# Second cross-attention of a decoder: exponential two slots behind its scores, four buffers of shifted scores

## What was changed

The exponential of unit n-2, not n-1, is taken in slot n, and the transposition of the probabilities and their copy out of PSUM are of unit n-3, not n-2. `shifted` and `top` get four buffers, one for each t, so that VectorE starts unit n when the exponential of unit n-4 is done. What follows in a sequence moves by one slot on TensorE, ScalarE and VectorE (values, transposition back, output projection, reciprocal and division, the sum with x, the copies `oS` and `oT`). The projections of the next group (`prepare`, `copy_prep`, `low_halves`) stay in their slots, so that on TensorE those at t = 1 and t = 3 now share a slot with products with V. No operation is added or taken away but at the ends of the phase.

```diff
--- before.py
+++ after.py
@@ -777,8 +777,8 @@
         Q = [sb(f"Q{u}", [128, QUADS, GT], F16) for u in range(2)]
         K = [sb(f"K{u}", [128, QUADS, QR, K4], F16) for u in range(2)]
         V = [sb(f"V{u}", [S2, GB * HEADS16, 32]) for u in range(2)]
-        top = [sb(f"top{i}", [S, QR]) for i in range(2)]
-        shifted = [sb(f"shifted{i}", [S, QR, S2]) for i in range(2)]
+        top = [sb(f"top{i}", [S, QR]) for i in range(QUADS)]
+        shifted = [sb(f"shifted{i}", [S, QR, S2]) for i in range(QUADS)]
         P = [sb(f"P{t}", [S, QR, S2]) for t in range(QUADS)]
         PT = [sb(f"PT{t}", [S2, GT]) for t in range(QUADS)]
         oS = sb("oS", [128, QUADS, S])
@@ -900,10 +900,9 @@
                     m = G * GB + b
                     for t in range(QUADS):
                         if there(G) and has(G) and t in POOLED:
-                            i = t % 2
                             pool.wait_ge(top_done, m * QUADS + t + 1)
-                            nc.gpsimd.tensor_tensor(shifted[i][:, :, :], shifted[i][:, :, :],
-                                                    top[i][:, :].unsqueeze(2).to_broadcast([S, QR, S2]), ALU.subtract).then_inc(pool_sub, 1)
+                            nc.gpsimd.tensor_tensor(shifted[t][:, :, :], shifted[t][:, :, :],
+                                                    top[t][:, :].unsqueeze(2).to_broadcast([S, QR, S2]), ALU.subtract).then_inc(pool_sub, 1)
                         if t == 0 and there(G) and has(G):
                             G1, b1 = (G, b + 1) if b + 1 < GB else (G + 1, 0)
                             if has(G1) and (not isinstance(m, int) or m >= 1):
@@ -997,22 +996,22 @@
                             scores(m + (t + 1) // QUADS, G, w, b + (t + 1) // QUADS, (t + 1) % QUADS)
                         elif has(G) and has(g):
                             scores(m + 1, g, u, 0, 0)
-                        if unit(n - 2):
-                            turn_probabilities(n - 2, (t - 2) % QUADS)
-                        if t in (0, 2):
+                        if unit(n - 3):
+                            turn_probabilities(n - 3, (t - 3) % QUADS)
+                        if t in (1, 3):
                             G1, w1, b1 = back(G, w, b, 1)
                             if seq(G1 * GB + b1):
-                                for q in ((0, 1) if t == 0 else (2, 3)):
+                                for q in ((0, 1) if t == 1 else (2, 3)):
                                     values(G1 * GB + b1, G1, w1, b1, q)
-                        if t == 0 and seq(m - 2):
+                        if t == 1 and seq(m - 2):
                             pe.wait_ge(os_copied, m - 1)
                             for i in range(QUADS):
                                 last = nc.tensor.transpose(pO[b % 2][:, i, :], oS[:, i, :], ident[:, :])
                             last.then_inc(back_done, 1)
-                        if t == 0 and seq(m - 3):
+                        if t == 1 and seq(m - 3):
                             pe.wait_ge(ot_copied, m - 2)
                             nc.tensor.matmul(pF[1], oT[:, :], wo[:, :], start=True, stop=True).then_inc(f_ready, 1)
-                        if t == 2 and seq(m - 2):
+                        if t == 3 and seq(m - 2):
                             pe.wait_ge(on_done, m - 1)
                             if seq(m - 3):
                                 pe.wait_ge(summed, m - 2)
@@ -1053,27 +1052,27 @@
                     for t in range(QUADS):
                         n = m * QUADS + t
                         if there(G):
-                            if t == 3 and seq(m - 1):
-                                act.wait_ge(pv_done, m * QUADS)
-                                if seq(m - 2):
-                                    act.wait_ge(back_done, m - 1)
-                                nc.scalar.activation(oS[:, :, :], pO[(b + 1) % 2][:, :, :], ACT.Copy).then_inc(os_copied, 1)
-                            if t == 3 and seq(m - 2):
-                                act.wait_ge(ot_ready, m - 1)
+                            if t == 0 and seq(m - 2):
+                                act.wait_ge(pv_done, (m - 1) * QUADS)
                                 if seq(m - 3):
-                                    act.wait_ge(f_ready, m - 2)
+                                    act.wait_ge(back_done, m - 2)
+                                nc.scalar.activation(oS[:, :, :], pO[b % 2][:, :, :], ACT.Copy).then_inc(os_copied, 1)
+                            if t == 0 and seq(m - 3):
+                                act.wait_ge(ot_ready, m - 2)
+                                if seq(m - 4):
+                                    act.wait_ge(f_ready, m - 3)
                                 nc.scalar.activation(oT[:, :], pF[0], ACT.Copy).then_inc(ot_copied, 1)
-                            if unit(n - 1):
-                                q, (m1, t1) = (t - 1) % QUADS, ((m, t - 1) if t else (m - 1, QUADS - 1))
+                            if unit(n - 2):
+                                q, (m1, t1) = (t - 2) % QUADS, ((m, t - 2) if t >= 2 else (m - 1, t + 2))
                                 act.wait_ge(*sub_wait(m1, t1))
-                                if there(n - 1 - QUADS):
-                                    act.wait_ge(pt_ready, n - QUADS)
-                                nc.scalar.activation(P[q][:, :, :], shifted[q % 2][:, :, :], ACT.Exp).then_inc(exp_done, 1)
-                            if unit(n - 2):
-                                q = (t - 2) % QUADS
-                                act.wait_ge(pt_ready, n - 1)
                                 if there(n - 2 - QUADS):
-                                    act.wait_ge(pv_done, n - 1 - QUADS)
+                                    act.wait_ge(pt_ready, n - 1 - QUADS)
+                                nc.scalar.activation(P[q][:, :, :], shifted[q][:, :, :], ACT.Exp).then_inc(exp_done, 1)
+                            if unit(n - 3):
+                                q = (t - 3) % QUADS
+                                act.wait_ge(pt_ready, n - 2)
+                                if there(n - 3 - QUADS):
+                                    act.wait_ge(pv_done, n - 2 - QUADS)
                                 nc.scalar.activation(PT[q][:, :], pT[q % 2][0:S2, :], ACT.Copy).then_inc(pt_copied, 1)
                         if has(g):
                             copy_prep(g, u, b, t)
@@ -1098,26 +1097,26 @@
                     for t in range(QUADS):
                         n, i = m * QUADS + t, t % 2
                         if there(G) and has(G):
-                            wide = top[i][:, :].unsqueeze(2).to_broadcast([S, QR, S2])
+                            wide = top[t][:, :].unsqueeze(2).to_broadcast([S, QR, S2])
                             dve.wait_ge(s_ready, n + 1)
-                            if there(n - 2):
-                                dve.wait_ge(exp_done, n - 1)
+                            if there(n - QUADS):
+                                dve.wait_ge(exp_done, n - QUADS + 1)
                             if modes[t] == "pe":
-                                nc.vector.tensor_reduce(top[i][:, :], pS[i][:, :, 0:S2], AX.X, ALU.max).then_inc(top_done, 1)
+                                nc.vector.tensor_reduce(top[t][:, :], pS[i][:, :, 0:S2], AX.X, ALU.max).then_inc(top_done, 1)
                                 dve.wait_ge(top_done, n + 1)
-                                nc.vector.tensor_tensor(shifted[i][:, :, :], pS[i][:, :, 0:S2], wide, ALU.subtract).then_inc(sub_done, 1)
+                                nc.vector.tensor_tensor(shifted[t][:, :, :], pS[i][:, :, 0:S2], wide, ALU.subtract).then_inc(sub_done, 1)
                             else:
                                 if t == 0:
                                     dve.wait_ge(bias_loaded[b % 2], (m - b % 2) * 8 + 16)
-                                nc.vector.tensor_tensor(shifted[i][:, :, :], pS[i][:, :, 0:S2], bias[b % 2][:, QR * t:QR * t + QR, :],
+                                nc.vector.tensor_tensor(shifted[t][:, :, :], pS[i][:, :, 0:S2], bias[b % 2][:, QR * t:QR * t + QR, :],
                                                         ALU.add).then_inc(s_read, 1)
                                 dve.wait_ge(*read_wait(m, t))
-                                nc.vector.tensor_reduce(top[i][:, :], shifted[i][:, :, :], AX.X, ALU.max).then_inc(top_done, 1)
+                                nc.vector.tensor_reduce(top[t][:, :], shifted[t][:, :, :], AX.X, ALU.max).then_inc(top_done, 1)
                                 if modes[t] == "dve":
                                     dve.wait_ge(top_done, n + 1)
-                                    nc.vector.tensor_tensor(shifted[i][:, :, :], shifted[i][:, :, :], wide, ALU.subtract).then_inc(sub_done, 1)
+                                    nc.vector.tensor_tensor(shifted[t][:, :, :], shifted[t][:, :, :], wide, ALU.subtract).then_inc(sub_done, 1)
                         if there(G):
```

(2 more changed lines are left out.)

## What the kernel has to compute

```python
def _L1_xattn_ref(x_q, x_kv, bias, Wq, Wk, Wv, Wo, W1, b1, W2, b2, g1, be1, g2, be2):
    H, D, DK = 16, 128, 8
    B, S, _ = x_q.shape                      # 64, 128
    def split(x):
        return x.reshape(B, -1, H, DK).transpose(0, 2, 1, 3)
    q, k, v = split(x_q @ Wq.T), split(x_kv @ Wk.T), split(x_kv @ Wv.T)
    scores = jnp.einsum('bhqd,bhkd->bhqk', q, k) / math.sqrt(DK) + bias   # bias (64, 16, 128, 77)
    p = jax.nn.softmax(scores, axis=-1)
    o = jnp.einsum('bhqk,bhkd->bhqd', p, v)
    o = o.transpose(0, 2, 1, 3).reshape(B, S, D)
    x = x_q + o @ Wo.T
    ...
```

## The kernel as it stood

| | before |
|---|---|
| time, median of 3 runs | 3853.31 us (3848.95 to 3854.89) |
| the profiled execution: time, span | 3846.43 us, 3844.9 us |
| mean granted TensorE clock, share of full | 0.931 |
| busy over the span: TensorE, VectorE, ScalarE, GpSimd | 80%, 72%, 66%, 34% |
| exponentials of this phase (`cross_P<-cross_shifted`) | 256, of 460 ns each |
| idle of ScalarE before them | 79.7 us, of which 47.5 us until a subtraction of GpSimd |
| idle of TensorE before the transposes of `cross_P` | 29.4 us, of which 27.6 us until the exponential |

### Its profile

One profiled execution on the slowest core, in us unless ns is written; L12 is line 12 of the kernel. 1 busy time (PEld: TensorE's weight loads), 2 busy tenths in 40 slices (PEclk: granted clock), 3 DMA queues, 4 the chain that ended last, 5 costly groups with the idle time before them and its releaser, 6 DMA issues. The chain is left out here.

```text
span 3844.9 us, 79689 instructions
## 1 busy us (share of the span) xinstructions
PE 3077.6 (80%) x23892; PEld 2198.6 (57%) x23892; DVE 2760.5 (72%) x7214; ACT 2539.9 (66%) x5664; POOL 1310.0 (34%) x1673
## 2 busy tenths in 40 slices
PE   6749987778996376888685898888787888888788
PEld 3427666447885264666453566666554566666545
DVE  6856665755665665888677888888654788888666
ACT  6737775544664244777575788888654788888755
POOL 0011220574443112333232444444321444444433
PEclk8869997898998697999898999999999899999999
DMA  4122333332223425655312000000011000000021
GB/s 155 54 90 87 94 92 102 103 105 65 63 62 123 135 85 170 180 174 171 111 63 82 14 20 22 19 16 22 27 49 52 17 20 22 19 16 22 17 81 55
DMA packets 170821, 276.49 MB, mean 72 GB/s; under 512 B 26043, under 2 KB 100965, under 8 KB 169957
## 3 DMA queue, kind: packets, MB, share of 16 engines
q1 hardware_dynamic: 133588, 145.28, 12.9%
q0 software_dynamic: 36864, 119.18, 9.2%
q10 hardware_dynamic: 176, 9.58, 0.7%
HBM read 196.43 MB, written 87.11 MB: 74 GB/s over the span
## 5 line engine op out<-in xcount | busy, mean ns | idle before, releaser
L2130 POOL TENSOR_TENSOR window_P<-window_P,window_rec 128x512 f32<-128x512 f32 x256 | 265.8, 1038 | 574.1 <-DVE window_rec L2323 574.1
L2250 ACT ACTIVATE window_P<-window_pS,window_bias,window_rn 128x128 f32<-128x128 f32 x1024 | 371.8, 468 | 5.7 <-DVE window_bias L2356 2.8
L2138 POOL TENSOR_TENSOR window_rot<-window_A,window_B 128x512 f32<-128x512 f32 x256 | 326.0, 1273 | 129.1 <-DVE window_B L2310 129.1
L2189 PE MATMUL window_pS<-window_kTm,window_qT 128*128 128x256 f32 x1024 | 268.5, 385 | 0.0
L2319 DVE TENSOR_REDUCE window_total<-window_P 128x4 f32<-128x512 f32 x256 | 175.5, 686 | 108.6 <-ACT window_P L2250 108.6
L2280 ACT ACTIVATE window_PT<-window_pT 128x512 f32<-128x512 f32 x256 | 139.1, 596 | 171.6 <-PE window_pT L2199 171.6
L1654 DVE SCALAR_TENSOR_TENSOR moe_Hf<-moe_pU,moe_act_g 128x512 f32<-128x512 f32 x208 | 143.3, 689 | 141.2 <-PE moe_pU L1404 85.9
L1513 ACT ACTIVATE moe_act_g<-moe_pG 128x512 f32<-128x512 f32 x208 | 125.7, 604 | 154.4 <-PE moe_pG L1404 107.3
L2189 PEld LDWEIGHTS window_pS<-window_kTm,window_qT 128*128 128x128 f32 x1024 | 199.5, 195 | 36.9 <-issue 1.1
L1338 POOL DMA_INDIRECT expert_rows<-moe_y,moe_xt x144 | 150.9, 1048 | 168.2 <-ACT moe_y L1469 133.0
L741 DVE TENSOR_REDUCE cross_top<-cross_pS 128x4 f32<-128x308 f32 x256 | 121.6, 477 | 118.8 <-PE cross_pS L559 110.8
(11 more groups left out here) (371 smaller groups left out, 9842.8 us busy)
## 6 DMA issues: line engine op xcount, KB each, us to landing
cross_bias<-in_bias POOLq DMA_DIRECT2D x64, 616.0 KB, 5.1
geglu_x<-tokens SPq DMA_DIRECT2D x48, 256.0 KB, 2.7
expert_slots<-in_empty_slots ACTq DMA_DIRECT2D x1, 9360.0 KB, 32.7
moe_xt<-expert_slots SPq DMA_DIRECT2D x36, 260.0 KB, 2.8
cross_x<-tokens SPq DMA_DIRECT2D x32, 256.0 KB, 3.1
cross_xr<-tokens SPq DMA_DIRECT2D x32, 256.0 KB, 2.9
moe_X<-expert_rows SPq DMA_DIRECT2D x16, 512.0 KB, 4.6
ffn_x<-tokens SPq DMA_DIRECT2D x32, 256.0 KB, 2.7
```

The costliest lines, as they stand in the source:

```text
L2130: nc.gpsimd.tensor_tensor(P[i][:, h, :], P[i][:, h, :], rec[:, h].unsqueeze(2).to_broadcast([S, 4, S]), ALU.mult).then_inc(p_normed, 1)
L2138: nc.gpsimd.tensor_tensor(rot[j][i][:, :, :], A[j][:, :, :], Bm[j][:, :, :], ALU.add).then_inc(rot_done, 1)
L2189: last = nc.tensor.matmul(pS[j][:, 2 * c:2 * c + 2, :], qT[:, 2 * j + c, :], kTm[:, 2 * j + c, :, :], start=False, stop=(c == 1), skip_gro ...
L2250: nc.scalar.activation(P[i][:, h, :], pS[h // 4][:, h % 4, :], ACT.Exp, bias=bias[:, h:h + 1], scale=rn[i][:, h:h + 1]).then_inc(exp_done, 1)
```

## Forecast, written ahead of the run

It took a loop of waits through GpSimd's subtraction, ScalarE's exponential and TensorE's transposes to bound the phase. Taking off 0.4 us for each of 64 sequences gave 3853 - 26 = 3827 us, between 3806 and 3852 us 8 times in 10.

## On the chip

New time over old: 0.9985, so close to no change.

The changed kernel takes 3848.41 us (median of 20 runs, 3843.73 to 3854.38) against 3852.98 us before (median of 20 runs); the ratio is 0.9985, with a 95% interval of 0.9979 to 0.9992. That is 4.6 us less, where 26 us had been forecast. The profiled execution has a span of 3845.2 us, against 3844.9 us before.

A forecast was written before the change was run, and what follows sets the result against it.

The forecast's parts named there:

- TensorE's own work is 5.7 us a sequence: In the changed phase, a sequence would cost 6.45 x 0.886 = 5.7 us if TensorE never waited.
- 6.45 us a sequence: Cost of a sequence in the phase before, read from 151 units between 1650 us and the end near 1895 us.
- the wait for GpSimd: ScalarE stands still 0.91 us until GpSimd's subtraction ends; 29.1 us over 38 sequences, which the change takes off the loop.
- the waits through GpSimd and the exponential: Subtraction, late exponential, then TensorE waiting 0.79 us before transposes: the loop said to separate 6.45 from 5.7 us.
- 0.4 us a sequence: Gain taken off, of 0.75 us in reach; some 0.35 of TensorE's 0.79 us wait was expected to stay.
- its share: VectorE busy 41.8 of 50 us in the phase's steady part, giving 5.4 us a sequence.
- The reason given for a slower time: Projections sharing fuller slots starve VectorE: 1.7 us for each of 16 groups, 27 us, 3880 us; slower chance 0.16.
- Four buffers: With the extra slot between subtraction and exponential, they were to end VectorE's waiting for ScalarE.

## Looking back

### Why the prediction was wrong

The cause of the small gain: the period of this phase was set, before and after the change, by a loop between VectorE and TensorE that passes through the sum with x, the addition of x to the projected output. VectorE reaches the sum in order and stands there until the output projection, which comes after the scores, the transposes and the products with V of TensorE's fullest slot, is done. Only then does it go on to the additions that free the score buffers, for which TensorE waits next. The change moved the output projection and the sum by the same one slot and left the loop in place. Near the end of the phase, where there are no projections of a next group, VectorE's part of the loop was 3.47 us in both kernels. With only this sum one slot later, so that VectorE had work ahead of it, the kernel before took 3828.4 us, a ratio of 0.9926 (0.9910 to 0.9943). The whole change gave 0.9985 (0.9979 to 0.9992): 4.6 us, in the forecast direction, but under a fifth of the 26 us. That 3848.4 us lies between 3806 and 3852 us is owed to the width of that range, as the path that was to give the gain was not the one that set the period.

**That TensorE's own work is 5.7 us a sequence was right.** The prediction's 6.45 us a sequence was read a little low from its rows (151 units in 245 us are 6.49 us), but 255 units of scores took 409.0 us of the phase before, 6.42 us a sequence. After the change TensorE was busy 45.3 of 50 us, at 6.30 us a sequence (401.3 us for 255 units of scores, four to a sequence), which is 5.7 us again. With the sum moved in the changed kernel it got to 46.95 of 50 us, so most of the waiting could be taken away.

**That the change would take the wait for GpSimd away was right.** ScalarE's idle time ahead of the exponentials fell from 79.7 to 1.4 us, and TensorE's wait for exponentials from 24.7 to 8.3 us over 370 us of the phase.

**The step that failed: that the waits through GpSimd and the exponential stand between 6.45 us and 5.7 us a sequence.** The prediction took the path subtraction, exponential, transposes as the loop, and priced 0.4 us a sequence off it, from the 0.79 us that TensorE waited ahead of one transposition. Over the phase TensorE's idle time ahead of the transposes was 29.4 us, 0.46 us a sequence, and it did fall by 0.30 us a sequence, to 10.5 us in all. But the period fell only from 6.42 to 6.30 us, 0.12 us, because TensorE then waited longer for VectorE, from 1500 to 1870 us 6.4 us more for score buffers and 5.1 us more for the divided values. Only where the late exponential lay inside the loop through the sum did it count: there it was 0.38 us, in the sequences without projections (6.07 to 5.69 us). The profile before had the true loop in it, VectorE idle for 32.3 us at the sum, in 56 waits of 57 sums from 1500 to 1870 us. The prediction did not name it; it had VectorE only by its share, 41.8 of 50 us or 5.4 us a sequence, by which it seems to have time. But the wait is in VectorE's one stream of instructions, and every addition behind it comes later by as much. The Trainium skill, PSUM — Partial Sum Buffer, section Engine vs sequencer instructions, says that the queues of ScalarE, VectorE and GpSimd are strict FIFO. The traces agree: in the changed kernel no addition of a next unit ran during the wait of 1.34 us ahead of the sum at 1811.28 us, though the next unit's scores, started at 1808.07 us and 0.31 us long, were to be had, and the addition began 0.20 us after the start of the sum.

**The reason given for a slower time was not what held most of the gain back.** It was that the next group's projections share slots with the products with V and starve VectorE, at 1.7 us for each of 16 groups. The groups got shorter, not longer, 26.04 us before and 25.69 us after. With the sum moved, the changed kernel, where three of the four projections share such slots, took 3826.9 us, and the kernel before, where one does, 3828.4 us, so the shared slots alone did not keep the changed kernel at 3848 us. With the projections of the changed kernel moved by a slot as well, and the sum where the change had put it, the kernel took 3860.0 us, a ratio of 1.0014 (1.0000 to 1.0029). Its trace shows groups of 25.05 us in place of 25.69 us, and 11.3 us of new waits for Q. So sharing the slots costs something, by the trace about 0.6 us a group, but what a version without the waits for Q would take was not measured.

**Four buffers.** The prediction counted on them for VectorE, which would no longer wait for ScalarE. That wait did go, from 9.5 to 0.8 us, with the four buffers alone in the kernel before, but that kernel took 3856.3 us, a ratio of 1.0001 (0.9991 to 1.0010): the wait moved to the sum, where it rose from 32.3 to 44.4 us.

**Where the gain lay.** The two kernels with the sum moved, one with and one without the change, took 3826.9 and 3828.4 us. Without the loop through the sum the later exponential is worth 3.2 us of the phase by one trace of each (390.1 against 393.3 us), and nothing that the times can tell. In both, VectorE now waits 8 to 10 us for the bias to be loaded; what bounds them was not tested. TensorE's direct wait for exponentials was the largest entry of its list before, and it was not what the period hung on. The Trainium skill, Perfetto Trace Analysis, section Optimization Strategies, advises, where the matmul engine waits for others, to optimize the engines that block the critical path. These runs agree, if that path is found by following the loop: the size of TensorE's own waits pointed at the exponentials, worth 4.6 us here, and the loop points at the sum, worth 27 us.

### What to carry to other kernels

Before pricing a wait, follow the loop: start at a wait, go round through each engine's program until the same step of the next period, and add up; the longest round sets the period, and a wait that lies on a shorter one can be taken away whole (79.7 to 1.4 us here) for almost nothing. Look first at an engine that waits for a product at the end of TensorE's fullest slot while TensorE's next products need work that stands behind that wait; a result that nobody needs soon should be fetched one slot later, behind work that is ready. A pipeline shift that moves both ends of a loop by the same slot does not break it.

### What was not expected

That one addition of 0.29 us, moved by one slot of its engine's program, was worth 27 us of 3856 us, with no operation or buffer added. And that a kernel with TensorE waiting 20.9 us for exponentials and ScalarE 25.8 us for GpSimd (the kernel before with the sum moved) cannot be told in time from one where ScalarE's wait for GpSimd is gone.
